# The first group's gate and up weights are dequantised in the V block instead of at the head of the feed-forward block

## What was changed

The eight gate and up units of the first group are dequantised in the V block, one with each of the row tiles 0 to 7, in buffers that lie in the unused part of `region2`. Their halves are stored to DRAM (`gu_dram`, 2 MB) as they are made, and read back into `wgu[0]` in the Wo block, by four loads that are issued ahead of the last load of Wo. The feed-forward block no longer has a dequantising lead; TensorE waits for the four loads instead. The loops of the V block are unrolled. The maxima of Wq, Wk and Wo are taken in the row tiles 8 to 15, two slices each. To make room for `wgu[0]`, the Wo block's tile `at` is gone: ScalarE writes the normed rows back into their PSUM tile and VectorE adds from there, and TensorE's next product into that tile waits for this sum. In attention the step that turns a head's row maxima into float16 moves from ScalarE to VectorE. The functions of the dequantisation (`load_unit`, `one_line`, `lines_below`, `lines_above`, `dequantise`, `weight_low`) are the same as before, moved ahead of the V block.

```diff
@@ -167,6 +167,7 @@
 
         qk_dram = nc.dram_tensor("qk_pairs", (2, HEADS, 2, D, S), F16, kind="Internal").ap()
         m_dram = nc.dram_tensor("row_max", (2, ST, P), F16, kind="Internal").ap()
+        gu_dram = nc.dram_tensor("first_gate_up", (2, 2, UNITS, P, CH), F16, kind="Internal").ap()
         x1_dram = nc.dram_tensor("x1_rows", (S, E), F32, kind="Internal").ap()
 
 
...
@@ -186,6 +187,7 @@
         coef = sb("coef", [P, 8], F32)
         minus_half = sb("minus_half", [P, 1], F32)
         eps = sb("eps", [P, 1], F32)
+        offsets = sb("offsets", [P, 9], F32)
         c04 = ctx.enter_context(ExitStack())
         ident = sb("ident", [P, P], F32, c04)
         ident_bf = sb("ident_bf", [P, P], BF16, c04)
...
@@ -310,6 +312,98 @@
 
 
 
+        d_st = loads("d_st", 2, 3)
+        s_off = signal("s_off")
+        s_c7 = signal("s_c7", 2)
+        s_L = signal("s_L", 1)
+        s_use = signal("s_use", 6)
+        s_nf = signal("s_nf")
+        s_w = signal("s_w", 2)
+        s_whi = signal("s_whi")
+        s_wlo = signal("s_wlo")
+        LEAD = 2 * UNITS
+        PER = 3 * UNITS
+        LINE_ROOM = [-2, -2, -1, 0, 1, 1, 2, 3]
+        d_keep = loads("d_keep", 2)
+        d_gu = loads("d_gu", 1, 4)
+
+        def dequant_buffers(rows):
+
+            cst, sst = rows[:, 0:2, :].bitcast(I32), rows[:, 2:4, :]
+            line, below, above, code7 = rows[:, 4:8, :], rows[:, 8:10, :], rows[:, 10, :], rows[:, 11, :]
+            return cst, sst, line, below, above, code7
+
+        def load_unit(sp, buffers, n, slot, m, g, q):
+            cst, sst = buffers[0:2]
+            sp.wait_ge(s_c7.sem, s_c7.room(n))
+            sp.wait_ge(s_w.sem, s_w.room(n))
+            cols = slice(q * CH, (q + 1) * CH)
+            sp.dma_start(cst[:, slot, :], codes[m][bass.ds(g, 1), :, cols].rearrange("a p c -> p (a c)")
+                         ).then_inc(d_st.sems[slot], 16)
+            for half in range(2):
+                sp.dma_start(sst[half * BLOCK:(half + 1) * BLOCK, slot, :],
+                             scales[m][bass.ds(g, 1), half, cols].to_broadcast([BLOCK, CH])
+                             ).then_inc(d_st.sems[slot], 16)
+
+        def one_line(a, buffers, n, k):
+            _, _, line, _, _, code7 = buffers
+            slope = (BELOW + ABOVE)[k][0]
+            a.wait_ge(s_use.sem, n * 6 + (6 + LINE_ROOM[k]))
+            a.activation(line[:, k % 4, :], code7, ACT.Identity, scale=slope,
+                         bias=offsets[:, k:k + 1]).then_inc(s_L.sem, 1)
+
+        def lines_below(a, buffers, n, slot, use):
+            cst, code7 = buffers[0], buffers[5]
+            a.wait_ge(d_st.sems[slot], d_st.done(use))
+            a.wait_ge(s_L.sem, s_L.done(n * 8 + (-1)))
+            a.activation(code7, cst[:, slot, :], ACT.Identity, bias=offsets[:, 8:9]).then_inc(s_c7.sem, 1)
+            a.wait_ge(s_c7.sem, s_c7.done(n))
+            for k in range(4):
+                one_line(a, buffers, n, k)
+
+        def lines_above(a, buffers, n):
+            for k in range(4, 8):
+                one_line(a, buffers, n, k)
+
+        def dequantise(v, buffers, n, slot, step):
+
+            _, sst, line, below, above, _ = buffers
+            b = below[:, slot, :]
+
+            def first(out, k, op):
+                v.wait_ge(s_L.sem, s_L.done(n * 8 + (k + 1)))
+                v.scalar_tensor_tensor(out=out, in0=line[:, k % 4, :], scalar=0.0,
+                                       in1=line[:, (k + 1) % 4, :], op0=op, op1=op).then_inc(s_use.sem, 1)
+
+            def more(out, k, op):
+                v.wait_ge(s_L.sem, s_L.done(n * 8 + k))
+                v.wait_ge(s_use.sem, n * 6 + (6 + {2: 1, 3: 2, 6: 4, 7: 5}[k]))
+                v.tensor_tensor(out, out, line[:, k % 4, :], op).then_inc(s_use.sem, 1)
+            if step == 0:
+                first(b, 0, ALU.min)
+            elif step < 3:
+                more(b, step + 1, ALU.min)
+            elif step == 3:
+                first(above, 4, ALU.max)
+            elif step < 6:
+                more(above, step + 2, ALU.max)
+            elif step == 6:
+                v.wait_ge(s_use.sem, n * 6 + 12)
+                v.tensor_tensor(b, b, above, ALU.add).then_inc(s_nf.sem, 1)
+            else:
+                v.wait_ge(s_nf.sem, s_nf.done(n))
+                v.tensor_tensor(b, b, sst[:, slot, :], ALU.mult).then_inc(s_w.sem, 1)
+
+        def weight_low(v, buffers, n, slot, m, lo_out, hi_out):
+            v.wait_ge(s_whi.sem, s_whi.done(n))
+            v.scalar_tensor_tensor(out=lo_out, in0=buffers[3][:, slot, :], scalar=col(wfac, G_ + m),
+                                   in1=hi_out, op0=ALU.mult, op1=ALU.subtract).then_inc(s_wlo.sem, 1)
+
+        FREE_TILE = 9
+        spare = region2[:, FREE_TILE * HEADS * VW:]
+        ahead = dequant_buffers(spare[:, 0:12 * 2 * CH].bitcast(F32).rearrange("p (r n) -> p r n", n=CH))
+        keep = spare[:, 24 * CH:28 * CH].rearrange("p (u a n) -> p u a n", u=2, a=2)
+
         c1 = ctx.enter_context(ExitStack())
         xt = sb("xt", [P, 2, E], F32, c1)
         ht = sb("ht", [P, 2, E], F32, c1)
...
@@ -343,17 +437,38 @@
 
             @block.sync
             def _(sp):
-                def step(i, it, u):
+                def rows(i):
                     sp.wait_ge(s_h.sem, s_h.room(i))
-                    sp.dma_start(xt[:, u, :], x_tiles[bass.ds(i, 1)].rearrange("a p e -> p (a e)")
-                                 ).then_inc(d_x.sems[u], 16)
+                    sp.dma_start(xt[:, i % 2, :], x_tiles[i]).then_inc(d_x.sems[i % 2], 16)
+
+                def weights(i):
                     sp.wait_ge(s_wm.sem, s_wm.room(i))
                     for m in range(3):
-                        sp.dma_start(wst[:, u, m, :], w_parts[m][bass.ds(i, 1)].rearrange("a p e -> p (a e)")
-                                     ).then_inc(d_ws.sems[u], 16)
-                with sp.Fori(0, ST // 2) as it:
-                    for u in range(2):
-                        step(it * 2 + u, it, u)
+                        sp.dma_start(wst[:, i % 2, m, :], w_parts[m][i]).then_inc(d_ws.sems[i % 2], 16)
+
+                def store_unit(n):
+                    m, q = divmod(n, UNITS)
+                    sp.wait_ge(s_wlo.sem, s_wlo.done(n))
+                    sp.dma_start(gu_dram[m, :, q].rearrange("a p c -> p a c"), keep[:, n % 2, :, :]
+                                 ).then_inc(d_keep.sems[n % 2], 16)
+
+                for u in range(2):
+                    rows(u)
+                for n in range(2):
+                    load_unit(sp, ahead, n, n % 2, n // UNITS, 0, n % UNITS)
+                for i in range(2):
+                    weights(i)
+                rows(2)
+                for i in range(ST):
+                    if i + 3 < ST:
+                        rows(i + 3)
+                    if 1 <= i <= LEAD:
+                        store_unit(i - 1)
+                    if i + 2 < LEAD:
+                        load_unit(sp, ahead, i + 2, i % 2, (i + 2) // UNITS, 0, (i + 2) % UNITS)
+                    if i >= ST // 2:
+                        for w in range(2 * (i - ST // 2) + 2, min(2 * (i - ST // 2) + 4, ST)):
+                            weights(w)
 
             @block.tensor
             def _(pe):
...
@@ -398,36 +513,68 @@
                                  vp[:, u, :, :].rearrange("p n (h d) -> p (n h) d", d=D), ACT.Copy,
                                  scale=QKV_DOWN).then_inc(s_vhi.sem, 1)
 
+                def first_high(n):
+                    m = n // UNITS
+                    a.wait_ge(s_w.sem, s_w.done(n))
+                    if n >= 2:
+                        a.wait_ge(d_keep.sems[n % 2], d_keep.done(n // 2 - 1))
+                    a.activation(keep[:, n % 2, 0, :], ahead[3][:, n % 2, :], ACT.Copy,
+                                 scale=col(wfac, G_ + m)).then_inc(s_whi.sem, 1)
+
+                a.sem_inc(s_c7.sem, s_c7.credit)
+                a.sem_inc(s_L.sem, s_L.credit)
+                a.wait_ge(s_off.sem, s_off.done(0))
                 hi(0, 0)
-                with a.Fori(0, ST // 2 - 1) as it:
-                    for u in range(2):
-                        hi(it * 2 + u + 1, 1 - u)
-                        v_hi(it * 2 + u, u)
-                hi(ST - 1, 1)
-                v_hi(ST - 2, 0)
-                v_hi(ST - 1, 1)
+                for i in range(ST):
+                    if i < LEAD:
+                        lines_below(a, ahead, i, i % 2, i // 2)
+                    if 1 <= i <= LEAD:
+                        first_high(i - 1)
+                    if i + 1 < ST:
+                        hi(i + 1, (i + 1) % 2)
+                    if i < LEAD:
+                        lines_above(a, ahead, i)
+                    if i == FREE_TILE:
+                        a.wait_ge(s_wlo.sem, s_wlo.done(LEAD - 1))
+                        for u in range(2):
+                            a.wait_ge(d_keep.sems[u], d_keep.done(LEAD // 2 - 1))
+                    v_hi(i, i % 2)
 
```

(187 more changed lines are left out.)

57 lines of the change are left out of this document (3 added, 54 removed).

## The program it belongs to

```python
def dequant_nf4(codes, scales):
    out_dim, in_dim = codes.shape
    vals = NF4[codes].reshape(out_dim, in_dim // BLOCK, BLOCK)
    return (vals * scales[:, :, None]).reshape(out_dim, in_dim)
...
x = x + _layernorm(_L0_attn_ref(_layernorm(x), Wq, Wk, Wv, Wo))
...
Wg = dequant_nf4(gate_codes, gate_scales)
Wu = dequant_nf4(up_codes, up_scales)
Wd = dequant_nf4(down_codes, down_scales)
gate = jnp.einsum('bsh,ih->bsi', h, Wg)      # h = _layernorm(x)
up = jnp.einsum('bsh,ih->bsi', h, Wu)
x = x + _layernorm(jnp.einsum('bsi,hi->bsh', silu(gate) * up, Wd))
```

## The kernel as it stood

| What | Value |
|---|---|
| median of the runs | 3079.66 us |
| the profiled execution: its time / its span | 3079.91 / 3078.1 us |
| TensorE busy | 2738.7 us (89%) |
| VectorE busy | 2106.7 us (68%) |
| ScalarE busy | 1830.1 us (59%) |
| GpSimd busy | 601.1 us (20%) |
| bytes moved by DMA | 209.43 MB |
| TensorE's idle time before the feed-forward matmuls of gate and up, whole kernel | 90.0 us |

### Its profile

The page is one execution under the profiler, slowest core; times in us unless marked ns, Lnnn a source line. Parts: engine busy times, 40 slices in busy tenths (PEclk is TensorE's granted clock), DMA queues, the critical chain, the costliest instruction groups (busy, mean ns, idle before and its releaser), DMA issues. The chain is left out here.

```text
span 3078.1 us, 55127 instructions
## 1 busy us (share of the span) xinstructions
PE 2738.7 (89%) x19792; PEld 1476.4 (48%) x19792; DVE 2106.7 (68%) x3522; ACT 1830.1 (59%) x2483; POOL 601.1 (20%) x399
## 2 busy tenths in 40 slices
PE   4998999789999999588808999999999999999996
PEld 2443444267777777444403444444444444444442
DVE  6544555577777777345567877877777777777867
ACT  2113434268888988712267677766767667676642
POOL 0000000067778878500120000000000000000002
PEclk9998999789999999899959999999999999999998
DMA  4312222322222221112221111111111111111124
GB/s 164 119 51 89 82 75 68 89 77 77 77 76 62 73 75 49 59 62 75 74 64 55 49 50 48 48 55 46 52 49 49 50 49 48 55 50 45 53 69 164
DMA packets 84361, 209.43 MB, mean 68 GB/s; under 512 B 13840, under 2 KB 14224, under 8 KB 83856
## 3 DMA queue, kind: packets, MB, share of 16 engines
q1 hardware_dynamic: 84112, 206.17, 21.5%
HBM read 172.49 MB, written 33.62 MB: 67 GB/s over the span
## 5 line engine op out<-in xcount | busy, mean ns | idle before, releaser
L1334 PE MATMUL gp<-region,wgu 128*128 128x512 f16 x4224 | 930.3, 383 | 90.0 <-DVE wgu L1492 90.0
L1371 ACT ACTIVATE line<-code,offsets 128x512 f32<-128x512 f32 x1056 | 697.1, 713 | 111.2 <-DVE below L1470 45.5
L1334 PEld LDWEIGHTS gp<-region,wgu 128*128 128x128 f16 x4224 | 415.7, 99 | 600.9 <-issue 109.9
L732 POOL TENSOR_TENSOR pt_pair<-probs,pt_pair 128x1024 f16<-128x1024 f32 (+1 forms) x256 | 524.2, 2072 | 167.0 <-ACT probs L900 162.7
L1347 PE MATMUL yp<-wd,inter 128*128 128x512 f16 x2112 | 464.8, 381 | 24.8 <-DVE wd L1492 17.7
L940 DVE TENSOR_REDUCE mx<-sx 128x1 f32<-128x512 f32 (+3 forms) x640 | 360.6, 604 | 144.4 <-PE sx L833 115.5
L305 POOL TENSOR_TENSOR st<-st,eps 128x1 f32<-128x1 f32 x64 | 22.3, 348 | 1883.0 <-DVE st L1018 1639.2
L895 ACT ACTIVATE pt_pair<-st,coef 128x1024 f16<-128x1024 f32 (+1 forms) x320 | 318.2, 994 | 70.3 <-PE st L814 55.8
L550 PE MATMUL pq<-region,wt_pair 128*128 128x512 f16 x1536 | 334.2, 381 | 15.3 <-DVE wt_pair L601 15.3
L1347 PEld LDWEIGHTS yp<-wd,inter 128*128 128x128 f16 x2112 | 206.2, 98 | 279.8 <-issue 25.5
L900 ACT ACTIVATE probs<-st,coef 128x1024 f32<-128x1024 f32 (+1 forms) x320 | 317.8, 993 | 6.9 <-POOL pt_pair L732 6.4
(11 more groups left out here) (116 smaller groups left out, 3442.2 us busy)
## 6 DMA issues: line engine op xcount, KB each, us to landing
qk_pairs<-r_pair SPq DMA_DIRECT2D x128, 128.0 KB, 2.1
k<-qk_pairs SPq DMA_DIRECT2D x48, 256.0 KB, 5.3
cst<-in_gate_codes SPq DMA_DIRECT2D x44, 256.0 KB, 2.7
sst<-in_gate_scales SPq DMA_DIRECT2D x88, 128.0 KB, 3.0
cst<-in_up_codes SPq DMA_DIRECT2D x44, 256.0 KB, 2.7
sst<-in_up_scales SPq DMA_DIRECT2D x88, 128.0 KB, 3.0
cst<-in_down_codes SPq DMA_DIRECT2D x44, 256.0 KB, 2.8
sst<-in_down_scales SPq DMA_DIRECT2D x88, 128.0 KB, 3.1
```

The costliest lines, as they stand in the source:

```text
L732: eng.tensor_tensor(pt_pair[:, n0(u, g) % PT_RING, 1, 0:w], probs[:, n0(u, g) % P_RING, 0:w], pt_pair[:, n0(u, g) % PT_RING, 0, 0:w], ALU. ...
L1334: mm = pe.matmul(gp[:, e % 2, m, :], wgu[:, par, m, a, col0:col0 + P], xnT[:, b, k, tok], start=(k == 0 and a == b), stop=(k == KT - 1 and ...
L1371: a.activation(line[:, k % 4, :], code7[:, :], ACT.Identity, scale=slope, bias=offsets[:, k:k + 1]).then_inc(s_L.sem, 1)
```

## Expected

Stages were bound differently: TensorE's wait for dequantised units at the feed-forward head, TensorE itself in the V block, Wo's loads in the Wo block. The terms -64 + 3 + 6 + 6 = -49 us gave 3030.0 us, range 3014 to 3046.

## Timing with the edit

The edit saved 1.5% of the run time.

The changed kernel took 3032.71 us (median of four runs, 3030.26 to 3034.51); the kernel before took 3079.66 us beside it (median of four runs, 3079.39 to 3082.06). The ratio is 0.9845 with a 95% interval of 0.9828 to 0.9862. The profiled execution has a span of 3031.7 us against 3078.1 us, 46.4 us less, and that difference is followed here.

The account below looks back on a forecast made before the run.

Parts of the forecast that it names:

- The wait at the head: Head of the feed-forward block: TensorE's 67.4 us wait for the last of eight dequantised units shrinks to a few, minus 64 us.
- The V block as the place of the units: V block: dearer tiles, a sooner first tile and maxima after the last V tile together cost plus 6 us.
- the cost of the tiles: V block: with a unit added, VectorE becomes the bound by half a microsecond in each of eight tiles, plus 4 us.
- An earlier start of the V block: V block: the first tile starts about 2 us sooner without its maxima.
- The maxima behind the last V tile: End of the V block: two tiles' maxima now stand after the last V tile, plus 4 us.
- The loads ahead of the last slice of Wo: Wo block: 2 MB of gate and up weights ahead of Wo's last load, worth 10 us, partly hidden: plus 6 us.
- The late down weights: Feed-forward block: VectorE first waits for a 13.8 us GpSimd memset, so the first group's down weights start late, plus 3 us.
- The rest, left at zero: Wo block's in-place ScalarE result and the attention maxima moved to VectorE: no effect on the time.

## Review

### Why the prediction was right or wrong

The kernel became 47 us faster, from 3079.66 to 3032.71 us, and the cause is one wait. Before the change TensorE stood still for 67.4 us at the head of the feed-forward block, while ScalarE and VectorE dequantised the first eight gate and up units; after it, TensorE waits 3.3 us there. With the eight units alone put back at that head, and all the rest of the change kept, the wait was 67.4 us again and the kernel took 3086.17 us, so moving them is worth 53.5 us.

- **The wait at the head, foreseen as minus 64 us: held.** From the last transpose of the Wo block to the first gate matmul it became 64.1 us shorter.
- **The V block as the place of the units, foreseen as plus 6 us: 5.2 us, but two of its three parts were wrong.** One step that failed is the cost of the tiles: VectorE was thought to need 11 us of an 11.5 us tile and to become the bound by half a microsecond in each of eight tiles, plus 4 us. It cost nothing. In four tiles with a unit VectorE was busy 10.25 us of 11.27 us a tile and TensorE all of it, and from the first to the last V matmul the block took 178.4 us against 178.3. Two things made the estimate too high. VectorE's own work of a tile was 6.2 us and not 6.5 (49.7 us in the first 90 us of V matmuls, in which TensorE ran 447 instructions at 56 a tile). And the mean durations of passes were added up, while passes that do not need each other overlap: in the kernel after, one of 1.23 us started at 106.28 us and the next at 107.42 us. Units added and maxima removed were counted as 4.4 us a tile; in the same 90 us VectorE was busy 79.5 us for 444 instructions, 10.0 us a tile, 3.8 us more. The margin is small: with one slice of the maxima, 1.8 us of VectorE, put back into every tile, a tile took 12.64 us instead of 11.24 us and the block 187.1 us.
- **An earlier start of the V block, foreseen as minus 2 us: it came 1.1 us later.** This is the other of the two. Without the maxima VectorE was indeed free, but the rows' inverse root is on GpSimd, whose first instruction of the block ran at 39.9 us before and at 41.1 us after; before, the maxima had covered that. VectorE now waited 5.6 us for it. In four further variants of the changed kernel the block began 1.2 to 2.3 us later than before.
- **The maxima behind the last V tile, foreseen as plus 4 us: 3.9 us.** TensorE waited 19.2 us for the first Q/K weights instead of 15.3 us, and 15.4 us again with the maxima spread over all tiles.
- **The loads ahead of the last slice of Wo, foreseen as plus 6 us: 4.8 us.** With the four loads behind that slice instead, the wait fell from 32.7 to 28.8 us and the kernel took 3026.92 us.
- **The late down weights, foreseen as plus 3 us: mis-sized, 9.4 us.** From the first gate matmul to the end of the first group's down matmuls the kernel needed 64.4 us instead of 54.9 us. The cause was named rightly, VectorE's wait for a GpSimd memset of 13.8 us. Two things were counted too low. VectorE made each of the four down units, with one eviction beside it, in 10.1 us, while the 48 matmuls that TensorE ran meanwhile took 10.4 us, so hardly anything of a late start was made up on the way: TensorE waited 7.2 us instead of 1.6 us for the down weights. And the prediction had no term for the clock. It fell to 0.50 during that wait, and the 48 down matmuls behind it took 12.9 us instead of 10.4 us; the gate and up matmuls ahead of it took 1.3 us longer than before, as they began with 5.4 us at 0.50 instead of 2.8 us. With VectorE's wait moved to the first addition, VectorE started 5.0 us sooner, TensorE waited 3.0 us, the clock stayed at 1.00, and the kernel took 3025.16 us.
- **The rest, left at zero:** attention became 1.7 us shorter. The step that turns the maxima into float16 took 0.34 us on either engine, but TensorE's 12.1 us of waits for it on ScalarE are gone, and 8.3 us of them came back as waits for VectorE's reductions. No run took that step back by itself, so this cause is read from the waits and not tested. The result written in place in the Wo block cost nothing that shows: from the first to the last transpose the block took 244.8 us against 244.0 us, and 244.1 us with the eight units put back at the head of the feed-forward block.

The working of the prediction gives 3079.66 - 49 = 3030.7 us and not the 3030.0 us that it states, which changes nothing here. The sum came out at minus 49 us against minus 46.4 us in the spans. The terms missed by minus 4, plus 3.1, minus 1.2 and plus 6.4 us, and what was left at zero came to minus 1.7 us. That the total is only 2.6 us off is luck: the tiles counted too high paid for most of the down weights counted too low.

What stays open: why GpSimd's first instruction of the V block runs when it does, and why the lower clock lasted longer at the head of the feed-forward block after than before; no run changed either by itself.

### What to carry to other kernels

A stage that feeds the next one and keeps the main engine idle can be worked off in an earlier stage, if the engines that do it have room there; count that room tile by tile, in tiles alone, and take movable work out of those tiles first. Then look at the new heads and tails: here 18 us of the 64 came back as work behind the last tile (3.9), a small load queued behind a large one (4.8), and a wait placed at the head of a program instead of at its first use (9.4). Moving a few lines took back 3.9 us of the second and 7.7 us of the third, each in a run of its own; no run had both. A wait of the main engine can cost more than its length: behind one of 7.2 us the next 48 matmuls took 2.5 us longer, at the lower clock.

### What the runs showed of the hardware

GpSimd slowed down beside VectorE passes with two inputs. Its inverse root on 128x1 in the V block of the kernel after, first in the tiles with a unit and then in those without (least, median and most ns):

```profile
L309 POOL TENSOR_TENSOR st<-st,minus_half x8: 944/948/1102, 51.1 to 133.5; 128x1 f32<-128x1 f32 x8
```

```profile
L309 POOL TENSOR_TENSOR st<-st,minus_half x5: 550/555/556, 157.9 to 203.2; 128x1 f32<-128x1 f32 x5
```

And in the tiles with a unit when the maxima are put back into them:

```profile
L309 POOL TENSOR_TENSOR st<-st,minus_half x7: 548/553/567, 51.6 to 130.1; 128x1 f32<-128x1 f32 x7
```

In the kernel after, the one that started at 111.07 us ran for 0.95 us while VectorE took passes with two inputs from SBUF. With the maxima put back the units are in the same tiles, but VectorE takes maxima, passes with one input, while the root is made (maxima from 79.14 us, root from 79.58 us), and the root takes 0.553 us. So it is not the units by themselves, but what runs beside it. The Trainium skill, page "SBUF — State Buffer", section "Who interferes with whom", states that a VectorE instruction with two SBUF inputs contends with a GpSimd instruction that reads SBUF. The traces agree, with 0.4 us for each root; here it cost nothing, since VectorE had other work until the root was there.

ScalarE's pass over 128x1024 from PSUM took 1.204 us when it wrote to SBUF and 1.177 us when it wrote back into PSUM. The Trainium skill, page "ScalarE: Activation LUTs", section "Step-by-step: what each stage is for", calls PSUM the nearer destination for ScalarE; the trace agrees, by 2%, and VectorE's sum that reads the result took 1.22 us from either memory.

TensorE's granted clock fell to 0.50, the lower of its two levels (1.2 of 2.4 GHz), while the engine stood still for 7.2 us, and 12 down matmuls ran in the next 5 us where 23 ran at 1.00. After waits of 3.0 us and 1.6 us at the same place it stayed at 1.00.
